# Half of the shared expert's down products moved behind the expert loop

### What does this kernel compute?

```python
hg = jnp.einsum('bsd,efd->bsef', x, shared_w_gate)      # 2 shared experts, F = 256
hu = jnp.einsum('bsd,efd->bsef', x, shared_w_up)
shared_out = jnp.einsum('bsef,edf->bsd', jax.nn.silu(hg) * hu, shared_w_down)
shared_out = shared_out / shared_w_gate.shape[0]
...
hg = jnp.einsum('ecd,efd->ecf', expert_in, w_gate)      # 64 routed experts
hu = jnp.einsum('ecd,efd->ecf', expert_in, w_up)
expert_out = jnp.einsum('ecf,edf->ecd', jax.nn.silu(hg) * hu, w_down)
...
return shared_out + sparse.reshape(B, S, D)
```

### Which lines change?

Tiles 0 to 3 keep their down products ahead of the expert loop, tiles 4 to 7 have them behind it. The activations of tiles 4 to 7 lie in a region of `zone` that the loop doesn't write, the one that the down weights had before. The weights `sd` of the first four tiles now lie where the loop writes its own activations, so they are loaded a second time, to `sd_late`. That is half of the normalised rows `xn`, which are no longer needed once they are scattered. That load is issued by SyncE within the first experts. The loads of the next layer's small weights (`s1w`, `s2w`) go to the region of the late activations, so they wait for the last late tile instead of the last expert.

```diff
-        sact = zone[:, 0:4096].rearrange("p (f n) -> p f n", f=4)
-        sd = zone[:, 4096:6144].rearrange("p (k n) -> p k n", k=4)
+        sact = [zone[:, o:o + 2048].rearrange("p (f n) -> p f n", f=4) for o in (0, 4096)]
+        sd = zone[:, 2048:4096].rearrange("p (k n) -> p k n", k=4)
+        sd_late = xn[:, HS:NT, :]
...
                 if e >= 6:
                     sp.wait_ge(dn_done, e - 5)
                     expert_weights((e - 2) % 4, e - 2)
+            sp.dma_start(sd_late, sdT.rearrange("(k p) n -> p k n", p=P)).then_inc(ld_late, 16)
             with sp.Fori(2, E0 // ER) as g:
...
-            sp.wait_ge(dn_done, E0)
+            sp.wait_ge(shd_done, NT)
             sp.dma_start(s1w, sw1T.rearrange("(k p) n -> p k n", p=P)).then_inc(ld_s1, 16)
...
-            for i in range(NT):
+            def add_shared(i):
                 ve.wait_ge(shd_done, i + 1)
                 v.scalar_tensor_tensor(xres[:, i, :], ps[:, 4 + i % 4, :], 1.0 / SH, xres[:, i, :], ALU.mult, ALU.add).then_inc(shd_evac, 1)
+
+            for i in range(HS):
+                add_shared(i)
...
+            for i in range(HS, NT):
+                add_shared(i)
+            ve.wait_ge(shd_evac, NT)
             ve.wait_ge(cnt_ready, 1)
             v.reciprocal(cnt[:], cnt[:])
...
-            for i in range(NT):
-                if i >= 4:
-                    pe.wait_ge(shd_evac, i - 3)
+
+            def shared_down(i, w):
                 for k in range(4):
-                    last = mm(ps[:, 4 + i % 4, :], sact[:, k, i * P:(i + 1) * P], sd[:, k, :], k == 0, k == 3)
+                    last = mm(ps[:, 4 + i % 4, :], sact[i // HS][:, k, i % HS * P:(i % HS + 1) * P], w[:, k, :], k == 0, k == 3)
                 last.then_inc(shd_done, 1)
+
+            for i in range(HS):
+                shared_down(i, sd)
             pe.wait_ge(cnt_ready, 1)
-            pe.wait_ge(shd_evac, NT)
+            pe.wait_ge(shd_evac, HS)
...
+            pe.wait_ge(ld_late, 16)
+            for i in range(HS, NT):
+                if i == NT - 2:
+                    for u in range(OS):
+                        pe.wait_ge(obb_ready[u], E0 // OS)
+                        pe.wait_ge(oa_ready[u], E0 // OS)
+                shared_down(i, sd_late)
             pe.wait_ge(ld_c, 32)
-            for u in range(OS):
-                pe.wait_ge(obb_ready[u], E0 // OS)
-                pe.wait_ge(oa_ready[u], E0 // OS)
+            pe.wait_ge(shd_evac, NT)
             for i in range(NT):
                 transpose_rows(2, i)
```

More of the change, by code:

```diff
@@ L218, in build @@
         ld_edge, ld_w0, ld_bc, ld_small = [sem(f"ld_{n}") for n in ("edge", "w0", "bc", "small")]
-        ld_shared, ld_down, ld_c, ld_s1 = [sem(f"ld_{n}") for n in ("shared", "down", "c", "s1")]
+        ld_shared, ld_down, ld_late, ld_c, ld_s1 = [sem(f"ld_{n}") for n in ("shared", "down", "late", "c", "s1")]
         const_ready = sem("const_ready")
@@ L652, in shared_evac @@
                 g = 4 + 2 * (j % 2)
-                nc.scalar.activation(sact[:, f, h * 512:(h + 1) * 512], ps[:, g, :], ACT.Silu).then_inc(sh_sil, 1)
+                nc.scalar.activation(sact[h][:, f, :], ps[:, g, :], ACT.Silu).then_inc(sh_sil, 1)
             sc.wait_ge(lgc_ready, 1)
@@ L964, in shared_mul @@
                 ve.wait_ge(sh_sil, j + 1)
-                blk = sact[:, j % 4, j // 4 * 512:(j // 4 + 1) * 512]
+                blk = sact[j // 4][:, j % 4, :]
                 v.tensor_tensor(blk, blk, ps[:, 5 + 2 * (j % 2), :], ALU.mult).then_inc(sh_act, 1)
```

### What did one profiled run look like?

One profiled execution on the slowest core, in us unless ns is written; L12 is line 12 of the kernel. 1 busy time (PEld: TensorE's weight loads), 2 busy tenths in 40 slices (PEclk: granted clock), 3 DMA queues, 4 the chain that ended last, 5 costly groups with the idle time before them and its releaser, 6 DMA issues.

```text
span 1032.8 us, 15764 instructions
## 1 busy us (share of the span) xinstructions
PE 905.8 (88%) x4785; PEld 609.2 (59%) x4786; DVE 408.6 (40%) x738; ACT 141.8 (14%) x290; POOL 207.3 (20%) x272
## 2 busy tenths in 40 slices
PE   4998789998999898999999899899827889999991
PEld 2455677785444655777775675677513338738770
DVE  5995655577721122211122122112217875321112
ACT  2102500012100011111111111111111111111110
POOL 1000000000773011211112111111147850030003
PEclk9965589999999898999999999999977999999996
DMA  9999960204443279977789979997946530077965
GB/s 318 397 386 387 387 254 1 82 1 163 179 183 135 97 260 350 362 263 266 259 320 367 375 248 353 354 386 252 354 134 177 163 96 1 1 271 282 340 227 183
DMA packets 74323, 248.23 MB, mean 240 GB/s; under 512 B 13071, under 2 KB 13711, under 8 KB 64416
## 3 DMA queue, kind: packets, MB, share of 16 engines
q1 hardware_dynamic: 53584, 200.08, 53.5%
q0 software_dynamic: 18816, 44.05, 12.7%
q10 hardware_dynamic: 1872, 3.41, 0.9%
HBM read 164.94 MB, written 83.36 MB: 240 GB/s over the span
## 4 chain that ended last, share of the span: by engine, by line
PE 74%; DVE 9%; DMA 9%; issue 5%; ACT 1%; POOL 1%; DVEq 0%; SPq 0%; POOLq 0%; ACTq 0%
PE ps L1190 61%; PE ps L1248 5%; PE ps L1388 4%; DMA zone<-sorted_in 3%; DMA ring<-in_we 2%; DVE xres L1105 2%; PE ps L1201 2%; PE ps L1390 1%; PE ps L1295 1%; DVE heads_mem L840 1%; DMA zone<-in_we 1%; DMA xres<-in_x 1%; DMA zone<-slot_out,gki 1%; DVE stats L774 1%; DMA zone<-sorted_out,d1i 1%
## 5 line engine op out<-in xcount | busy, mean ns | idle before, releaser
L1190 PE MATMUL ps<-zone 128*128 128x128 f32 (+4 forms) x1198 | 218.7, 368 | 27.2 <-DVE zone L802 15.0
L1190 PEld LDWEIGHTS ps<-zone 128*128 128x128 f32 (+1 forms) x1198 | 146.1, 176 | 84.5 <-issue 71.0
L546 POOL DMA_DIRECT2D slot_out<-xnT x128 | 73.9, 578 | 365.9 <-ACT xnT L605 358.7
L1190 PE MATMUL ps<-ring,zone 128*64 128x256 f32 (+1 forms) x568 | 106.2, 436 | 6.4 <-issue 4.0
L1032 DVE TENSOR_TENSOR zone<-zone,ps 128x256 f32<-128x256 f32 (+1 forms) x49 | 23.0, 470 | 222.1 <-ACT zone L671 222.1
L1190 PE MATMUL ps<-zone,ring 128*128 128x128 f32 (+1 forms) x704 | 99.4, 300 | 3.4 <-DMA ring<-in_we 1.8
L539 POOL DMA_INDIRECT slot_in<-xn,dki x48 | 47.6, 992 | 266.7 <-issue 266.4
L1190 PEld LDWEIGHTS ps<-zone,ring 128*128 128x128 f32 x704 | 96.1, 193 | 7.3 <-issue 6.9
L1021 DVE COPY zone<-ps 128x512 f32<-128x512 f32 (+1 forms) x77 | 58.0, 753 | 89.1 <-PE ps L1388 50.4
L1190 PE MATMUL ps<-cur_hi,S 128*128 128x512 f32 x192 | 78.3, 408 | 9.9 <-issue 5.4
L605 ACT ACTIVATE xnT<-ps 128x512 f32<-128x512 f32 (+1 forms) x109 | 59.1, 543 | 183.4 <-PE ps L1190 123.8
(11 more groups left out here) (229 smaller groups left out, 886.8 us busy)
## 6 DMA issues: line engine op xcount, KB each, us to landing
ring<-in_we SPq DMA_DIRECT2D x39, 1536.0 KB, 9.2
zone<-in_we SPq DMA_DIRECT2D x32, 1536.0 KB, 9.8
slot_in<-zone SPq DMA_DIRECT2D x1, 24576.0 KB, 68.5
slot_out<-zone SPq DMA_DIRECT2D x1, 16384.0 KB, 110.8
zone<-slot_in SPq DMA_DIRECT2D x36, 256.0 KB, 7.9
spare<-in_we SPq DMA_DIRECT2D x6, 1536.0 KB, 9.1
slot_out<-xnT POOLq DMA_DIRECT2D x54, 128.0 KB, 7.3
zone<-slot_in SPq DMA_DIRECT2D x46, 128.0 KB, 7.8
```

The source lines that it names most:

```text
L546: pool.dma_start(rows_, src).then_inc(o_stored[u], 16)
L1190: return t_.matmul(o, l, r, start=start, stop=stop)
```

### How fast was the old version?

| | |
|---|---|
| median of 3 runs | 1036.11 us (1030.16 to 1037.31) |
| the profiled execution | 1034.45 us, span 1032.8 us |
| TensorE matmul (PE) busy | 905.8 us, 88% |
| VectorE (DVE) busy | 408.6 us, 40% |
| GpSimd (POOL) busy | 207.3 us, 20% |
| DMA moved | 248.23 MB, mean 240 GB/s |
| chain that ended last | PE 74%, DVE 9%, DMA 9%, issue 5% |

### What did the forecast say?

TensorE's eight shared down tiles were taken to bound the loop's start, then expert 0's rows after the change. 12.0 - 0.5 - 1.5 - 0.5 = 9.5 us gain, so 1026.5 us, range 1021 to 1033.

### Faster or slower?

Run time went down by 0.84%.

| | before | after |
|---|---|---|
| median of 20 runs each, taken side by side | 1032.71 us | 1023.75 us |
| ratio to before, 95% interval | | 0.9916 (0.9899 to 0.9934) |
| the profiled execution's span | 1032.8 us | 1020.1 us |
| PE busy | 905.8 us | 904.4 us |
| DMA moved | 248.23 MB | 249.28 MB |

The change makes the kernel faster by 8.7 us (0.0084 of 1032.71), with 6.8 to 10.4 us as the interval. The two profiled executions differ by 12.7 us, more than the medians. Undisturbed executions of the changed kernel alone lie between 1016.99 and 1030.50 us, so one pair of traces is read stage by stage, and not by its ends.

A forecast was written before the change was run, and what follows sets the result against it.

The forecast's parts named there:

- The loop's start: Head of the expert loop: released by expert 0's rows at 327 instead of TensorE at 339.0, bringing 12.0 us, not 13.9.
- The start's cost in clock: Ahead of the expert loop: a longer pause of TensorE may cost half a microsecond.
- The second load: First experts: 1.05 MB more of down weights needs 2.9 us; about half surfaces as waits for expert weights, 1.5 us.
- The step's way of counting: Second load in the first experts: about half of its 2.9 us on full DMA engines (356 GB/s) surfaces, 1.5 us.
- The late tiles: Behind the loop: 13.9 us in TensorE's idle 20.88; VectorE begins 4 us late, catches up but for some 0.5 us.

### Why was the prediction right in its sum?

The forecast was 1026.5 us: a gain of 9.5 us, as 12.0 at the loop's start less 0.5, 1.5 and 0.5 given back, off the 1036.11 us of three earlier runs. The median after is 1023.75 us, and the gain measured beside the kernel before (1032.71 us) is 8.7 us (6.8 to 10.4). The main cause of the gain is the loop's start. Four of the eight shared down tiles no longer stand ahead of the expert loop, and its first transposition comes 19.5 us after the block of these tiles begins, instead of 30.0: 10.5 us sooner. That the sum came so near is in part luck, for its gain was too large by 1.5 us, and what it gave back was too large in one place and too small in another.

- **The loop's start, forecast at 12.0 us: right in its mechanism, mis-sized, measured 10.5.** The forecast said that the gain would be cut from 13.9 us to what the rows of expert 0 allow, because the scatter ahead of them doesn't move. In the changed kernel TensorE waited 5.52 us for these rows. With all eight tiles taken from the head it waited 20.86 us and still entered 3.25 us behind the issue of the row loads, where the changed kernel entered 3.22 us behind it. With eight scatters fewer the loop started 16.2 us instead of 19.5 us after the down block began, and behind TensorE's own work again. The size was read from one trace, in which the row loads go out 15.0 us behind the block's beginning. In the changed kernel it was 16.3 us, and 16.2 in the kernel before with only the second load added, so executions differ here without the change. This is 1.3 us of the miss. The other 0.3 us is the entry: the forecast let the loop begin with the landing of the rows, 2.9 us after their issue, and it began after 3.22. On the clocks of the two traces the start came 11.34 us earlier, but 0.88 us of that was there when the block began.
- **The start's cost in clock, forecast at 0.5 us: hardly seen.** TensorE stood idle for 5.52 us ahead of the loop instead of 2.25, but from 2 to 6 us behind the loop's start the granted clock was 0.50, the lower of its two levels (1.2 of 2.4 GHz), in both kernels. In the first 10 us of the loop the granted clock was 0.64 instead of 0.66, which would be some 0.2 us by an estimate from these two figures. In the 74 us from 6 us behind the start it was no lower than before: 0.99 instead of 0.92.
- **The second load, forecast at 1.5 us: its price in the changed kernel stays open.** With it, the weights of the first experts landed in 12.8 us, and in 9.8 with the load moved to the loop's end. Added alone to the kernel before it cost 2.8 us (0.3 to 5.3). Moved to the loop's end in the changed kernel it gained nothing (ratio 0.9927 against 0.9916, with intervals that overlap), so it is either hidden at both places or costs about as much at both. The loop lasted 418.4 us in the mean of four traces with it at the first experts and 417.6 without, which the scatter covers. TensorE's idle time in the loop's first 90 us was 0.1 to 1.4 us above that of three changed kernels without it there. The step's way of counting, half of the load's own time on the DMA engines, didn't carry over to more loads: three more would cost 4.5 us by it, and cost 12.3. With the load made four times the loop lost 12.5 us, most of it in one wait of 10.89 us, because SyncE was held in its issue for 8.48 us and the next weights went out late. By that trace what counts is when the loads behind it are issued and land, against what the weight buffers cover. The Trainium skill, "DMA: Bandwidth & Descriptors", section "Queues, rings and completion order", states that on each DMA engine the descriptors of one queue are consumed in ring order. The traces fit that but don't show the order itself: the weights that share SyncE's queue with the single load landed in 12.8 us instead of 9.8. The Trainium skill, "Perfetto Trace Analysis", section "DMA Instruction — HWDGE (DVE, Sync)", states that the profiled window of an issue leaves out the movement of the data. The trace agrees: the single load's issue took 1.44 us and its landing 12.9.
- **The late tiles, forecast at 0.5 us: mis-sized, measured 1.05.** VectorE took its first gathered rows 16.59 us after the last expert's down product instead of 12.69, 3.9 us later, as forecast (4). Each of the six additions of the first tile took 0.75 us, as forecast too, but one began 0.85 us after the other, though the trace shows no wait for a row: the forecast left out the 0.10 us between them, 0.5 us in all. They ended 21.61 us after that product instead of 20.56. With the late half left out, the way to the next layer took 22.96 us, before 22.86, after 23.91.

So 10.5 less 1.05 leaves 9.4 us, inside the interval of the measured 8.7 (6.8 to 10.4). Whether the second load takes a part of the 0.7 us between them was not shown, and the interval doesn't ask for it. The 12.7 us between the two profiled spans hold more: 0.88 us from ahead of the block, 0.77 from a loop that took 416.52 instead of 417.29 us, and 1.6 behind the next layer's beginning. None of these was shown to come from the change. The last stretch took 252.0 us after, 253.6 before and 256.5 with the load at the loop's end, with 13 tiles in the last layer in all three, so it scatters by more than 1.6.

### What carries over to other kernels?

Work moved off an engine's path pays only up to what releases the next step then: find that second releaser in the trace ahead of the change, here the row loads, and count to it instead of the length of the removed work. Where two traces are compared, count from a point ahead of which they do the same, here the beginning of the down block, and read the distance to the releaser from more than one execution: here it differed by 1.3 us. A load added to a queue that feeds a prefetch delays what stands behind it in that queue: here one such load cost little that could be seen, and with four TensorE stalled once for 10.89 us. And where a later stage does as much work as the values ask for, an experiment that leaves out part of the result changes that work too: count its tiles before its time is compared.

### What did the runs show of the hardware?

Four loads of 1.05 MB issued one behind another on SyncE's queue did not all issue alike: the first took 0.42 us, the second 1.41, the third 0.64, and the fourth 7.81, in which SyncE issued nothing else. The last two landed in 18.9 us (median), the first two in 14.4; alone among the expert weights such a load landed in 12.9. The same single load took 1.44 us to issue in the changed kernel and 0.44 at the loop's end. There the second of the two loads of the same size behind it took 6.86 us to issue; in the changed kernel, where the moved load isn't ahead of it, it took 0.51. Why an issue is held like this wasn't tested.
